# Turning the weight tiles in f32 and taking their sign out of PSUM, with 40 of 64 tiles and the second unit's mixer moved into the first unit's first layer

**Trace summary.** One profiled execution on the slowest core, in us unless ns is written; L12 is line 12 of the kernel. 1 busy time (PEld: TensorE's weight loads), 2 busy tenths in 40 slices (PEclk: granted clock), 3 DMA queues, 4 the chain that ended last, 5 costly groups with the idle time before them and its releaser, 6 DMA issues.

```text
span 2375.2 us, 32418 instructions; the slowest of 8 cores (2367.6 to 2375.2 us)
## 1 busy us (share of the span) xinstructions
PE 2134.9 (90%) x10698; PEld 1020.6 (43%) x10828; DVE 1402.7 (59%) x2163; ACT 822.3 (35%) x966; POOL 371.1 (16%) x776
## 2 busy tenths in 40 slices
PE   3234479999999999999999999999999999999997
PEld 1112334444444444444444444444444444444443
DVE  6976644757474755647474747566564747583303
ACT  2335943242515142332424151514233242415140
POOL 3020011121212021202112121202111121211100
PEclk9556579999999999999999999999999999999999
DMA  7314732221304141322222140413132211303010
GB/s 231 125 56 141 242 128 72 89 72 54 124 27 143 36 133 36 107 71 98 71 71 99 45 134 27 142 37 122 47 107 72 97 64 62 117 27 115 28 63 36
DMA packets 58148, 211.91 MB, mean 89 GB/s; under 512 B 6360, under 2 KB 6526, under 8 KB 57728
## 3 DMA queue, kind: packets, MB, share of 16 engines
q1 hardware_dynamic: 57984, 209.83, 26.7%
HBM read 172.06 MB, written 37.75 MB: 88 GB/s over the span
## 4 chain that ended last, share of the span: by engine, by line
PE 66%; DVE 18%; issue 10%; ACT 3%; DMA 1%; DVEq 1%; POOL 1%; SPq 0%; ACTq 0%; POOLq 0%
PE pb L433 37%; PE pc L451 21%; PE pc L411 4%; DVE u L811 3%; PE pb L394 2%; PE pt L361 2%; ACT gel L572 2%; DVE pool L878 2%; DVE pool L876 2%; DVE raw L761 1%; DVE u L826 1%; DVE raw L763 1%; DVE n2fm L734 1%; DVE u L805 1%; DVE xs L863 1%
## 5 line engine op out<-in xcount | busy, mean ns | idle before, releaser
L451 PE MATMUL pc<-w2r,gel 128*128 128x512 fp8e4 x4096 | 914.7, 379 | 0.0
L433 PE MATMUL pb<-n2fm,w1r 128*128 128x512 bf16 x4015 | 890.4, 379 | 25.2 <-DVE n2fm L734 21.5
L433 PEld LDWEIGHTS pb<-n2fm,w1r 128*128 128x128 fp8e4 x4096 | 400.1, 98 | 506.9 <-issue 27.7
L451 PEld LDWEIGHTS pc<-w2r,gel 128*128 128x128 bf16 x4096 | 396.0, 98 | 455.8
L609 ACT ACTIVATE gel<-pb,b1col,a1col 128x512 bf16<-128x512 f32 x512 | 396.5, 774 | 536.5 <-PE pb L433 536.5
L583 ACT ACTIVATE pool<-pool,rsn 128x1024 f32<-128x1024 f32 x128 | 157.9, 1234 | 762.6 <-POOL rsn L297 762.6
L292 POOL TENSOR_SCALAR te<-mv 128x1 f32<-128x1 f32 x256 | 74.7, 292 | 1901.9 <-DVE mv L767 1892.1
L295 POOL TENSOR_TENSOR rsn<-te,mhalf 128x1 f32<-128x1 f32 x256 | 188.7, 737 | 38.3 <-POOL te L292 0.6
L876 DVE TENSOR_TENSOR pool<-pc,a2rep 128x1024 f32<-128x1024 f32 x64 | 78.1, 1220 | 171.2 <-PE pc L451 171.2
L855 DVE TENSOR_TENSOR pool<-pc,n1tm 128x1024 f32<-128x1024 f32 x64 | 78.3, 1224 | 163.3 <-PE pc L411 162.9
L734 DVE COPY n1fm<-pt 128x1024 bf16<-128x1024 bf16 x64 | 44.0, 690 | 214.8 <-PE pt L361 214.8
(11 more groups left out here) (107 smaller groups left out, 1388.9 us busy)
## 6 DMA issues: line engine op xcount, KB each, us to landing
w1r<-scr_w SPq DMA_DIRECT2D x128, 512.0 KB, 3.3
xl<-x SPq DMA_DIRECT2D x64, 512.0 KB, 6.5
gel<-w SPq DMA_DIRECT2D x64, 512.0 KB, 4.9
xs<-x SPq DMA_DIRECT2D x64, 512.0 KB, 6.5
out<-xs SPq DMA_DIRECT2D x64, 512.0 KB, 2.9
scr_w<-w1r SPq DMA_DIRECT2D x8, 512.0 KB, 5.5
w2r<-B_mat SPq DMA_DIRECT2D x2, 1024.0 KB, 7.8
w2r<-C_mat SPq DMA_DIRECT2D x1, 2048.0 KB, 18.1
```

What stands on the lines that cost most here:

```text
L433: mm = e.matmul(pb[hb % 2][:, :], w[:, k * 512 + hbq * 128:k * 512 + (hbq + 1) * 128], n2fm[:, k * T:(k + 1) * T], start=(k == 0), stop=(k ...
L451: mm = e.matmul(pcm[m % 2][:, ng * 512:(ng + 1) * 512], gel[:, hb * T + m * 128:hb * T + (m + 1) * 128], w2r[:, hb * H + ng * 512:hb * H + ...
```

**Old kernel.**

| what | value |
|---|---|
| profiled execution, whole | 2376.71 us |
| its span on the slowest core | 2375.2 us |
| TensorE busy (span) | 2134.9 us (90%) |
| VectorE, ScalarE busy | 1402.7 us (59%), 822.3 us (35%) |
| TensorE clock granted, 0 to 300 us, by 60 us | 0.99, 0.56, 0.59, 0.61, 0.50 |
| TensorE clock granted, 360 to 975 us | 1.00 |
| weight tiles: idle of TensorE before their 512 transposes, up to 320 us | 118.7 us, 66.4 of it ended by ScalarE, 43.6 by VectorE |
| one gelu of 128x512 out of PSUM (ScalarE, 512 of them) | 774 ns |

**Task.**

```python
def layer(x):                            # x [16, 4096, 1024] f32
    x = x + layernorm(mixer(layernorm(x)))
    return x + layernorm(ffn(layernorm(x)))

def mixer(x):      # P = 256 damped oscillators, two input and two output columns each
    Bu = einsum('blh,pht->blpt', x, B_mat)
    # per step and oscillator a 2x2 matrix M from steps, G and A; F1, F2 = Bu times factors
    _, xs = associative_scan(compose, (M, F), axis=1)     # along the sequence
    Cy = einsum('blpt,hpt->blht', xs[second half], C_mat)
    return Cy[..., 0] - Cy[..., 1] + x * D_vec

def binarize(w):   return mean(abs(w), axis=1, keepdims=True) * sign(w)
def ffn(x):        # w1 [4096, 1024], w2 [1024, 4096]
    h = gelu(x @ binarize(w1).T + b1)
    return h @ binarize(w2).T + b2
```

**Patch.** The eight bf16 transposes of a weight tile become eight f32 transposes straight from the loaded tile, four to a PSUM bank (`four`). ScalarE takes the sign of each half tile out of PSUM and writes it as fp8 to its place (`wsgn`), so VectorE's copies of weight tiles are gone; ScalarE also takes over the copies of the turned B, C and of the first unit's input. The w1 pieces are built in the free slots of `XS`. The absolute sums stay with ScalarE, but for 16 tiles of w2 whose sum VectorE takes (`wabs`). Only 24 tiles are made before the first unit's `ffn1`; the other 40 are placed between its 32 blocks, and so is the whole mixer of the second unit up to its C matmuls. `a2rep` is made within the first unit's second layer. Square roots of the setup go to GpSimd. Placement of the third unit's mixer in the first unit's second layer is shifted; from the second unit on the order is as before. The diff is cut to its core.

```diff
@@ -17,8 +17,8 @@
 T = 512
 EPS = 1e-5
 NSLOT = 7
-NSTAGE = 6
-NSGN = 4
+NEARLY = 24
+SCRATCH = 1024
 
 
...
-        slots16 = XS.ap().bitcast(BF16)
-        cv16 = slots16[:, 4 * 2 * H:4 * 2 * H + 4096]
+        slots8 = XS.ap().bitcast(FP8)
+        BANK = {}
 
         def stage(j):
-            r = j % NSTAGE
-            return stageF[:, r * H:(r + 1) * H]
-
-        def sgn(j):
-            r = 2 * NSTAGE + j % NSGN
-            return gel[:, r * H:(r + 1) * H]
+            if j < 32:
+                return stageF[:, (j % 8) * H:(j % 8 + 1) * H]
+            return wst[j % 4][:, :] if j % 4 < 3 else pool[2][:, :]
+
+        def staged(j):
+
+            return (d_wst[j % 8], 16 * (j // 8 + 1)) if j < 32 else (d_wst[8 + j % 4], 16 * ((j - 32) // 4 + 1))
+
+        def turned(p):
+            return slots8[:, (4 + p % 3) * 4 * H:(5 + p % 3) * 4 * H]
+
+        def by_dve(j):
+            return j >= 32 and j % 2 == 0
 
...
             def load_w(j):
-                if j >= NSTAGE:
-                    e.wait_ge(act_done, A_["wabs", j - NSTAGE])
+                back = j - 8 if j < 32 else j - 4
+                if j == 35:
+                    e.wait_ge(dve_done, V_["x1", 0, 3])
+                elif j >= 36 and by_dve(back):
+                    e.wait_ge(dve_done, V_["wabs", back])
+                elif 8 <= j < 32 or j >= 36:
+                    e.wait_ge(act_done, A_["wabs", back])
                 src = (d_w1[j * 128:(j + 1) * 128, :] if j < 32 else
                        d_w2[(j - 32) // 4 * 128:((j - 32) // 4 + 1) * 128, (j % 4) * 1024:(j % 4 + 1) * 1024])
-                e.dma_start(out=stage(j), in_=src).then_inc(d_wst[j % NSTAGE], 16)
+                e.dma_start(out=stage(j), in_=src).then_inc(staged(j)[0], 16)
 
...
+            def four(srcs, *name):
+                b = bank(*name)
+                for k in range(4):
+                    tr = e.transpose(ptf[b][:, k * 128:(k + 1) * 128], srcs[k], id32[:, :])
+                tr.then_inc(pe_done, 1)
+                E_.did(*name)
 
             def pump(n):
                 for j in range(wn[0], min(64, wn[0] + n)):
-                    e.wait_ge(act_done, A_["wsgn", j])
-                    s = sgn(j)
-                    eight([s[:, k * 128:(k + 1) * 128] for k in range(8)])
-                    E_.at["wt", j] = E_.n
+                    e.wait_ge(*staged(j))
+                    s = stage(j)
+                    for h in range(2):
+                        four([s[:, (4 * h + k) * 128:(4 * h + k + 1) * 128] for k in range(4)], "w", j, h)
                 wn[0] = min(64, wn[0] + n)
 
...
+            cview = bcF[:, 4096:8192].rearrange("q (db pq t) -> q db pq t", db=8, t=2)
+
+            def b_turn(t_, pbk):
+                e.wait_ge(act_done, A_["b16", pbk])
+                eight([bview[:, pbk, hb * 128:(hb + 1) * 128, t_] for hb in range(8)], "cB", t_ * 2 + pbk)
+
+            t1(0, 0)
+            t1(0, 1)
+            b_turn(0, 0)
+            b_turn(0, 1)
+            t1(0, 2)
+            t1(0, 3)
+            b_turn(1, 0)
+            b_turn(1, 1)
             for b in range(2):
                 b_group(0, b)
-            e.wait_ge(gp_done, G_["c16"])
+            pump(8)
+            e.wait_ge(d_BC[1], 16)
             for kphi in range(4):
-                eight([cview[:, db, (kphi % 2) * 128:(kphi % 2 + 1) * 128, kphi // 2] for db in range(8)])
-                E_.at["cC", kphi] = E_.n
-            pump(6)
+                for h in range(2):
+                    four([cview[:, 4 * h + db, (kphi % 2) * 128:(kphi % 2 + 1) * 128, kphi // 2] for db in range(4)],
+                         "cC", kphi, h)
+            pump(2)
             b_group(0, 2)
             pump(2)
             b_group(0, 3)
-            pump(6)
-            for m in range(2):
-                c_tile(0, m)
-            pump(2)
+            pump(8)
+            c_tile(0, 0)
+            c_tile(0, 1)
+            pump(1)
             c_tile(0, 2)
-            pump(2)
+            pump(1)
             c_tile(0, 3)
-            pump(4)
-            if NU > 1:
-                for i in range(4):
-                    t1(1, i)
-                b_group(1, 0)
-                b_group(1, 1)
+            pump(1)
             t3(0, 0)
             t3(0, 1)
-            if NU > 1:
-                pump(2)
-                b_group(1, 2)
-                pump(2)
-                b_group(1, 3)
+            pump(NEARLY - 23)
             t3(0, 2)
             t3(0, 3)
-            pump(64)
-            e.wait_ge(dve_done, V_["dia"])
-            for ng in range(2):
-                mm = e.matmul(pcm[0][:, ng * 512:(ng + 1) * 512], pool[1][:, 0:128], pool[0][:, ng * 512:(ng + 1) * 512],
-                              start=True, stop=True)
-            mm.then_inc(pe_done, 1)
-            E_.did("a2rep")
-
-            for u in range(NU):
+
...
+
+            for hb in range(32):
+                ffn1(0, hb)
+                pump(2 if hb % 4 == 0 else 1)
+                if NU > 1:
+                    if hb in (8, 9, 13, 14):
+                        t1(1, (8, 9, 13, 14).index(hb))
+                    if hb in (15, 16, 18, 20):
+                        b_group(1, (15, 16, 18, 20).index(hb))
+                    if hb in (27, 28, 30, 31):
+                        c_tile(1, (27, 28, 30, 31).index(hb))
+            for m in range(4):
+                for hb in range(32):
+                    ffn2(0, m, hb)
+                    if m == 0 and hb == 20:
+                        e.wait_ge(dve_done, V_["dia"])
+                        e.wait_ge(act_done, A_["gelu", 0, 31])
+                        for ng in range(2):
+                            mm = e.matmul(pb[ng][:, :], wst[1][:, 0:128], wst[0][:, ng * 512:(ng + 1) * 512],
+                                          start=True, stop=True)
+                        mm.then_inc(pe_done, 1)
+                        E_.did("a2rep")
+                    if NU > 2:
+                        if m == 1 and hb in (4, 10, 20, 28):
+                            t1(2, (4, 10, 20, 28).index(hb))
+                        if m == 2 and hb in (4, 16):
+                            b_group(2, (4, 16).index(hb))
+                        if m == 3 and hb in (0, 12):
+                            b_group(2, 2 + (0, 12).index(hb))
+                    if NU > 1:
+                        if m == 2 and hb in (10, 24):
...
@@ -565,17 +653,60 @@
             wn = [0]
 
             def pump(n):
+
                 for j in range(wn[0], min(64, wn[0] + n)):
-                    e.wait_ge(d_wst[j % NSTAGE], 16 * (j // NSTAGE + 1))
-                    if j >= NSGN:
-                        e.wait_ge(pe_done, E_["wt", j - NSGN])
-                    e.activation(sgn(j), stage(j), AF.Sign).then_inc(act_done, 1)
-                    A_.did("wsgn", j)
-                    acc = a1col[:, j:j + 1] if j < 32 else a2acc[:, j - 32:j - 31]
-                    e.wait_ge(act_done, A_["wsgn", j])
-                    e.activation(stage(j), stage(j), AF.Abs, accum_out=acc).then_inc(act_done, 1)
+                    for h in range(2):
+                        if j < 32:
+                            p, hbq = j // 4, j % 4
+                            if hbq == 0 and p >= 3 and h == 0:
+                                e.wait_ge(d_w1w[p % 3], 16 * (p // 3))
+                            elif j < 12 and hbq == 0 and h == 0:
+                                e.wait_ge(pe_done, E_["b2rep"])
+                            dst = turned(p).rearrange("q (k j) -> q k j", k=8)[:, 4 * h:4 * h + 4, hbq * 128:(hbq + 1) * 128]
+                        else:
+                            db, q = (j - 32) // 4, j % 4
+                            if j == 32 and h == 0:
+                                e.wait_ge(pe_done, E_["cC", 3, 1])
+                            dst = w2r.ap().rearrange("q (b d) -> q b d", b=32)[:, q * 8 + 4 * h:q * 8 + 4 * h + 4,
+                                                                             db * 128:(db + 1) * 128]
+                        e.wait_ge(pe_done, E_["w", j, h])
+                        e.activation(dst, ptf[BANK.get(("w", j, h), 0)][:, :].rearrange("q (k j) -> q k j", k=4), AF.Sign,
+                                     saturate=False).then_inc(act_done, 1)
+                        A_.did("wsgn", j, h)
+                    if by_dve(j):
+                        continue
+                    if j < 32:
+                        e.activation(stage(j), stage(j), AF.Abs, scale=1.0 / H,
+                                     accum_out=a1col[:, j:j + 1]).then_inc(act_done, 1)
+                    else:
+                        e.activation(stage(j), stage(j), AF.Abs, accum_out=a2acc[:, j - 32:j - 31]).then_inc(act_done, 1)
                     A_.did("wabs", j)
                 wn[0] = min(64, wn[0] + n)
+
...
+            def t1_out(v, i):
+                e.wait_ge(pe_done, E_["t1", v, i])
```

(335 more changed lines are left out.)

266 lines of the change are left out of this document (116 added, 150 removed).

**Predicted.** Only the start-up changes, paced by ScalarE (about 123 us in the first layer) and TensorE: start at 160 us plus 148 puts the second layer near 308 instead of 383; less later losses, 64 us gained: 2312 us, range 2283 to 2346.

**Effect.** Faster: a run takes 5.2% less time than it did.

The changed kernel takes 2253.0 us (2252.43 and 2253.53, of executions in which both dies kept their clock) against 2376.57 us, a ratio of 0.948 (95% interval 0.9461 to 0.9499): 123.6 us less, about twice the 64 us that were forecast. The profiled execution took 2253.53 us, its span 2252.0 us.

What follows compares the result with a forecast made beforehand.

Steps and rivals of the forecast that it cites:

- A tile comes to about 2.8 us of ScalarE: Weight tiles of the start-up: two signs of 512 at the gelu's 0.77 us raise ScalarE's time from about 2.3 us.
- I put the start of the first layer at 160 us, within 145 to 185: First unit's first layer, at 320.2 us before, starts at 160 us, after 24 tiles (66 us of ScalarE) and the front.
- the tables and the first mixer's chain remain: Ahead of the first layer: besides 24 tiles, tables and first mixer's chain stay; that mixer is freed of pumped copies.
- The first layer with its guests lasts about 148 us: First unit's first layer with 40 tiles and second unit's mixer: 125 to 165 us, say 148, instead of 63.
- 0.27 to 0.54 us for an f32 turn at the low clock, half at the high one: TensorE's 320 f32 transposes in the first layer, priced from a quarter of a 512-column f32 matmul: 43 to 87 us.
- A few microseconds go later: After the second layer's start: late scale and third unit's shifted mixer cost a few microseconds, ScalarE-TensorE coupling some more.
- The way to the other side: Low-clock f32 transposes in lockstep with ScalarE: first layer past 210 us, front past 180, kernel 2385 us; slower 0.06.

**Why the prediction had the direction right and the size wrong.**

- **Main cause of the 123.6 us.** The setup itself got shorter, by more than the work moved under the first layer hid. With all 64 weight tiles and the second unit's mixer put back ahead of the first layer, the kernel took 2299.5 us, 77 less than the 2376.6 before; having 40 tiles and that mixer beside the first layer brings at most the other 46.5 (2253.0 us). Put back singly, the tiles cost 35.7 us and the mixer 21.0. The forecast had made a tile of the setup dearer (2.8 us of ScalarE instead of 2.3) and looked for its 64 us in the move.
- **What shortened the setup.** With tiles and mixer both ahead, the first layer starts at 229.2 us instead of 320.2, 91 earlier; 14 of these are given back later in the kernel. Of the 91, 43.5 lie ahead of the first mixer's output sums, which start at 86.3 us in the changed kernel (86.6 with both ahead) and at 129.8 before. VectorE's timeline divides them: first the kernel before (start of the tables, start of what follows them), then the changed kernel (the same, and the sums), each with start us, us, what:
```profile
48.49 0.64 DVE L717 MEMSET gab<- 128x1 f32 x4
85.53 7.33 DVE L731 CAST w1r<-pt 128x1024 fp8e4<-128x1024 bf16 x6
```
```profile
22.08 0.64 DVE L891 MEMSET gab<- 128x1 f32 x4
53.67 2.49 DVE L947 TENSOR_TENSOR n1tm<-drep,n1tm 128x1024 bf16<-128x1024 bf16 x4
86.28 1.24 DVE pool L1013
```
  So 26.4 us are there when the tables start (22.1 instead of 48.5 us), 5.4 come within the tables, from which the copies of the turned C are gone, and 11.7 between tables and sums, where VectorE had made 14 copies of weight tiles, 16.7 us. In the first part the order of the x loads is a share: with the old order back alone the tables start at 36.0 us and the kernel took 2263.3 us, 10.3 more. From the sums to the first layer much the same work takes 143 us with both ahead and took 190 before; 7 of that difference are the scale `a2rep`, which moved into the second layer.
- **"A tile comes to about 2.8 us of ScalarE": mis-sized.** It took 2.0 us. The sign was priced at the 0.77 us of a gelu of the same shape, although the kernel's own sign of 1024 at 1.04 us said less for half of it; and durations were added as if neighbours did not overlap. The sign took 0.61 to 0.62 us on average, and 1.09 for a pair. The Trainium skill ("ScalarE: Activation LUTs", What ACT_TABLE_LOAD costs) gives 186 ns plus 0.833 ns per element, 93 ns more for each per-partition scale or bias, and 93 ns of overlap between neighbours; an estimate from it is 0.61 us for a sign of 512 and 0.80 for the gelu, which has both. The trace agrees: means of 614 to 621 and of 776 to 800 ns.
- **"I put the start of the first layer at 160 us, within 145 to 185": mis-sized, the larger part of the miss.** It was 121.5. Of the 57 us by which the second layer starts before the forecast (251.0, not 308), 38.5 come from this step. The tile's price makes 18 of them (24 tiles at 2.0 us are 48 us of ScalarE, not 66), and the start of the tiles 10.6: the forecast had them begin at 50 us, and the first sign came at 39.4. For the tables and the mixer's chain, as far as they were not hidden beside the tiles, it left the 44 us from 116 to 160; they needed 34. Behind the last two stands the step "the tables and the first mixer's chain remain": the forecast freed the mixer of VectorE's copies, but put at nothing that all of the front would come earlier, the tables by 26.4 us.
- **"The first layer with its guests lasts about 148 us": 129.5, the other 18.5.** The two engines were the right ones. ScalarE was priced too high, 123 us against 94.4 busy; TensorE's 114 to 163 us held only at its low end, 115.4 busy. The limit changes within the layer (three windows of it: window, its length, busy time of TensorE, its weight loads, VectorE, ScalarE and GpSimd, clock, DMA share, GB/s):
```profile
131.00:150.00 19.00, 15.96 (x96) 9.99 (x96) 1.22 (x1) 18.99 (x34) 0.00 (x0) 1.00 0.24 86
150.00:182.00 32.00, 25.74 (x166) 16.08 (x166) 10.47 (x14) 24.94 (x43) 2.11 (x6) 0.95 0.78 231
182.00:212.00 30.00, 28.62 (x172) 17.34 (x170) 20.47 (x29) 18.46 (x34) 0.00 (x0) 1.00 0.79 238
```
  First ScalarE is full (18.99 of 19 us), then neither engine, then TensorE nearly (28.62 of 30). Near 235 us TensorE waits 2.5 us for a tile whose buffer came free late, behind VectorE's scans.
- **"0.27 to 0.54 us for an f32 turn at the low clock, half at the high one": too dear.** Eight take 0.87 us between matmuls at the high clock, 0.11 each, and 1.94 at the low one, 0.24 each (first two lines, then the third):
```profile
194.41 1.04 PE L429 MATMUL pt<-id,wst 128*128 128x128 f32 x8
195.28 1.89 PE L507 MATMUL pb<-n2fm,w1r 128*128 128x512 bf16 x8
113.41 1.94 PE L429 MATMUL pt<-id,gel 128*128 128x128 f32 x8 [2.76 <-DVE n2fm L900]
```
  By TensorE's busy time the 320 turns in the layer came to 43.5 us, the low end of the forecast's 43 to 87. Most of it is hidden besides: turning the tiles as bf16 saved 15.7 us of TensorE in that layer, 5.5 us of the layer and 1.5 us of the kernel, which is within the spread of its runs.
- **"A few microseconds go later": right.** The forecast took 11 off in all, and 9 were lost in the first unit's second layer and the second unit's first.
- **The way to the other side**, turns at the low clock in lockstep with ScalarE and a first layer past 210 us, did not come: the granted clock was 0.91 and 0.97 of full speed in the two windows from 120 to 240 us, with first-layer matmuls between the turns.

Shown by runs are the two shares, 77 and 46.5, the load order's 10.3, and that turning in f32 rather than bf16 costs the kernel next to nothing. No run puts the old route of the tiles (VectorE's copies) or GpSimd's conversions back, so how the rest of the 77 divides between them and the higher clock stays open; what is said of it above was read from the traces alone.

**What to carry to other kernels.**

When work is moved under a busy stage, ask first what else the change does to the time ahead of that stage: a run with the work put back ahead of it tells the two apart, and here the larger share (77 of 123.6 us) was not the move's. Price an operation from a row of the same function, or at least of the same kinds of operands, and a stream of operations from the distance between starts, not from the sum of durations. Before blaming a placement for what its removal costs, look whether the new order has made a buffer wait for an engine that is busy with something else.

**What the runs showed of the hardware.**

Tiny operations of VectorE stalled while GpSimd worked. In the timeline of the kernel before, operations on 128x2 that elsewhere take 0.16 us lasted up to 5.4 us as GpSimd scaled B:
```profile
13.80 5.66 DVE L700 TENSOR_SCALAR pv<-pv 128x2 f32<-128x2 f32 x2
13.96 10.90 POOL L306 TENSOR_SCALAR n2fm<-w2r,pv 128x2048 bf16<-128x2048 f32 x2 [12.80 <-DVE pv L700]
19.56 3.58 DVE L694 TENSOR_TENSOR pv<-pv 128x2 f32<-128x2 f32 x1
23.25 1.63 DVE L700 TENSOR_SCALAR pv<-pv 128x2 f32<-128x2 f32 x1
24.99 1.22 DVE L694 TENSOR_TENSOR pv<-pv 128x2 f32<-128x2 f32 x5
```
Three of these operations took 10.6 us together (5.4, 3.6 and 1.6) while GpSimd ran its two of 5.46 us each; the change moved the scaling to ScalarE (2.0 us each), and with that some 10 us of VectorE's chain ahead of the tables went. The Trainium skill ("SBUF — State Buffer", Who interferes with whom) says that VectorE, in its two-port modes, contends with GpSimd for a shared pair of ports, which the one that issues first holds for its whole instruction while the other blocks. The trace agrees for the two stalled TENSOR_SCALAR, which ended with GpSimd's instructions (19.5 and 24.9 us); the TENSOR_TENSOR between them was held up too, but ended at 23.1 us, within GpSimd's second.

Turns of f32 and of bf16 met different clocks. In the kernel after, TensorE did nothing but f32 turns from 39 to 63 us, with waits between; its clock fell to half at 50 us and came back before 54 us without a matmul:
```profile
46.00:48.00 2.00, 1.11 (x8) 0.84 (x8) 1.21 (x8) 2.00 (x6) 0.00 (x0) 1.00 0.63 217
50.00:52.00 2.00, 1.76 (x8) 1.57 (x8) 1.69 (x3) 2.00 (x5) 0.00 (x0) 0.50 0.59 225
52.00:54.00 2.00, 1.44 (x9) 0.84 (x8) 1.79 (x4) 1.83 (x5) 0.00 (x0) 0.98 1.02 416
54.00:62.00 8.00, 5.61 (x39) 4.92 (x40) 7.77 (x14) 6.23 (x13) 0.00 (x0) 1.00 0.94 288
```
With bf16 turns in their place the clock fell to half and stayed there; from 54 us that run turns C, still in f32, and the clock rose in that stretch:
```profile
42.00:54.00 12.00, 6.33 (x48) 4.06 (x48) 9.89 (x23) 12.00 (x25) 0.00 (x0) 0.52 0.87 240
56.00:58.00 2.00, 1.95 (x9) 1.53 (x8) 2.00 (x4) 1.22 (x3) 0.00 (x0) 0.50 1.05 231
58.00:60.00 2.00, 1.91 (x9) 1.46 (x8) 2.00 (x3) 1.19 (x2) 0.00 (x0) 0.60 0.83 252
60.00:62.00 2.00, 1.80 (x12) 1.35 (x12) 1.92 (x5) 1.64 (x3) 0.00 (x0) 1.00 0.97 393
```
A small part of what cheaper turns save is paid back so: the first-layer matmuls of that run took 403 ns on average instead of 395. The Trainium skill ("TensorE: Matmul & The Clock Gate", Part 4: PE-mode transpose) says that the high clock does not engage for turns, beside a measurement of bf16 ones; the trace agrees for the bf16 turns here and not for the f32 ones.
